# A decoder kernel on one core: the second normalization of the dense part on ScalarE

## The edit

The scale-and-shift form of the second normalization, x * rstd + shift, goes to ScalarE as four activations for each group. VectorE makes the shift, -mean * rstd, for the four batches of a group in one instruction. ScalarE does these activations at the head of its step, ahead of the two evictions. VectorE gets a wait before it overwrites a buffer of h that ScalarE may still read.

```diff
+        moe_shift = sb("moe_shift", [P, NB], scope=m_scope)
...
                 if k >= 2:
-                    G = k - 2
-                    if G >= 3:
-                        e.wait_ge(rows_out[G % 3], 16 * (G // 3))
-                        e.wait_ge(M.t2, G - 2)
-                    normalize(e, AT2[G], G, lambda i: hB[:, G % 3, i, :],
-                              lambda i: n2_t[:, G % 3, i, :]).then_inc(M.n2, 1)
+                    g = group(k - 2)
+                    e.wait_ge(N.rstd, AT2[k - 2] + 1)
+                    e.scalar_tensor_tensor(moe_shift[:, g], mv[:, g, 0], -1.0, rstd[:, g], ALU.mult,
+                                           ALU.mult).then_inc(M.n2_shift, 1)
...
                     e.wait_ge(M.prod, G + 1)
+                    if G >= 3:
+                        e.wait_ge(M.n2, G - 2)
                     e.tensor_tensor(hB[:, G % 3, :, :], bank4(2 + s), x_tok[:, group(G), :], ALU.add)
...
         def dense_scalar(e):
             for k in range(NG + 2):
+                if k >= 2:
+                    G = k - 2
+                    e.wait_ge(M.n2_shift, G + 1)
+                    if G >= 3:
+                        e.wait_ge(rows_out[G % 3], 16 * (G // 3))
+                        e.wait_ge(M.t2, G - 2)
+                    for i in range(GB):
+                        b = G * GB + i
+                        ins = e.activation(n2_t[:, G % 3, i, :], hB[:, G % 3, i, :], ACT.Identity,
+                                           scale=rstd[:, b:b + 1], bias=moe_shift[:, b:b + 1])
+                    ins.then_inc(M.n2, 1)
                 if k < NG:
                     e.wait_ge(M.t1, k + 1)
```

More of the change, by code:

```diff
@@ L1358, in build @@
                     "hot_hi1 hot_used routed xg_turned xT gate_up g wide h2 down y_out gathered0 gathered1 "
-                    "gathered2 gathered3 scattered0 scattered1 scattered2 scattered3 y_in0 y_in1 y_in2 y_in3 scaled shift mixed "
+                    "gathered2 gathered3 scattered0 scattered1 scattered2 scattered3 y_in0 y_in1 y_in2 y_in3 scaled shift n2_shift mixed "
                     "rows_out0 rows_out1 rows_out2")
```

## The program it belongs to

```python
h = x + jnp.einsum('bsh,oh->bso', _layer_norm(x, ln1_g, ln1_b), attn_w)
t = _layer_norm(h, ln2_g, ln2_b).reshape(-1, H)
logits = jnp.einsum('th,eh->te', t, gate_w)
top_vals, top_idx = jax.lax.top_k(logits, TOP_K)
...
return h + out.reshape(B, S, H)
```

## The kernel as it stood

| | before |
|---|---|
| median of 3 runs | 1348.74 us |
| lowest, highest | 1346.91, 1352.6 us |
| profiled execution: time, span | 1354.03, 1352.2 us |
| busy: PE, PEld, DVE | 1012.1, 809.1, 752.6 us |
| busy: ACT, POOL | 577.5, 616.8 us |
| granted TensorE clock, mean | 0.835 |

### Profiler output for the unedited kernel

The page is one execution under the profiler, slowest core; times in us unless marked ns, Lnnn a source line. Parts: engine busy times, 40 slices in busy tenths (PEclk is TensorE's granted clock), DMA queues, the critical chain, the costliest instruction groups (busy, mean ns, idle before and its releaser), DMA issues. The chain is left out here.

```text
span 1352.2 us, 32803 instructions
## 1 busy us (share of the span) xinstructions
PE 1012.1 (75%) x12748; PEld 809.1 (60%) x12748; DVE 752.6 (56%) x2060; ACT 577.5 (43%) x1141; POOL 616.8 (46%) x809
## 2 busy tenths in 40 slices
PE   8966788888666479999945799999999974118730
PEld 4443566665555279999934677777787753115420
DVE  3666678888687933333354834555555533752215
ACT  2334445555221067777756224555545450005410
POOL 0003455656442347777743534544555220056864
PEclk9978889999865579999975969999999996558775
DMA  9102100000001011111143000001111000002324
GB/s 390 42 1 84 48 25 25 25 25 2 2 24 39 1 32 47 47 47 50 44 131 137 23 2 3 23 21 40 40 41 40 19 18 16 1 6 41 42 32 130
DMA packets 42359, 61.01 MB, mean 45 GB/s; under 512 B 5329, under 2 KB 34516, under 8 KB 40800
## 3 DMA queue, kind: packets, MB, share of 16 engines
q1 hardware_dynamic: 31968, 45.78, 9.8%
q0 software_dynamic: 10240, 13.12, 4.6%
HBM read 44.21 MB, written 15.20 MB: 44 GB/s over the span
## 5 line engine op out<-in xcount | busy, mean ns | idle before, releaser
L986 DVE TENSOR_REDUCE x_peak<-ps 128x4 f32<-128x308 f32 x256 | 110.6, 474 | 123.6 <-PE ps L872 123.6
L697 POOL TENSOR_TENSOR x_d<-x_r,x_m 128x648 f32<-128x648 f32 x64 | 105.5, 1649 | 88.7 <-DVE x_m L560 87.6
L870 PE MATMUL ps<-x_kB,x_qT 32*128 32x256 f32 x512 | 133.3, 445 | 3.7 <-DVE x_peak L986 1.0
L896 PE MATMUL ps<-x_qT,x_kB 32*128 32x128 f32 (+1 forms) x1280 | 128.2, 317 | 6.1 <-ACT x_pT L1101 6.1
L149 POOL TENSOR_SCALAR veps<-mv 128x4 f32<-128x4 f32 x64 | 17.3, 270 | 224.9 <-DVE mv L144 224.8
L1729 DVE TENSOR_TENSOR tile_h<-tile_g,ps 128x512 f32<-128x512 f32 x72 | 49.5, 688 | 118.8 <-PE ps L1675 118.8
L1097 ACT ACTIVATE x_pT<-ps 128x512 f32<-128x512 f32 x128 | 76.3, 596 | 88.2 <-PE ps L893 87.7
L896 PEld LDWEIGHTS ps<-x_qT,x_kB 32*128 32x128 f32 (+1 forms) x1280 | 98.1, 188 | 9.4 <-ACT x_pT L1101 8.8
L648 ACT ACTIVATE x_pT<-ps 128x768 f32<-128x768 f32 x64 | 51.9, 811 | 104.1 <-PE ps L494 104.0
L1756 POOL DMA_INDIRECT moe_y<-tile_y,rt_dst x72 | 73.1, 1015 | 45.3 <-issue 30.6
L870 PEld LDWEIGHTS ps<-x_kB,x_qT 32*128 32x128 f32 x512 | 64.4, 194 | 32.6 <-issue 14.2
(11 more groups left out here) (356 smaller groups left out, 2701.1 us busy)
## 6 DMA issues: line engine op xcount, KB each, us to landing
x_ctx<-ctx_win SPq DMA_DIRECT2D x8, 768.0 KB, 4.2
x_ctx<-ctx_rep SPq DMA_DIRECT2D x8, 720.0 KB, 4.9
moe_y<-moe_y SPq DMA_DIRECT2D x16, 256.0 KB, 3.5
expert_w<-w_T SPq DMA_DIRECT2D x3, 1024.0 KB, 9.6
x_T_sb<-x_T SPq DMA_DIRECT2D x2, 1024.0 KB, 7.8
x_tok_sb<-x_tok SPq DMA_DIRECT2D x1, 2048.0 KB, 14.2
expert_w<-gate_T SPq DMA_DIRECT2D x1, 2048.0 KB, 20.6
expert_w<-up_T SPq DMA_DIRECT2D x1, 2048.0 KB, 24.7
```

Source lines behind the costliest of these rows:

```text
L697: e.tensor_tensor(c_d[:, u % 2, :, :, 0:WIN], windows(u), c_m[:, u % 2, :].unsqueeze(1).unsqueeze(3).broadcast_to([P, 3, 8, WIN]), ALU.sub ...
L870: e.matmul(to[:, :, 0:64].rearrange("p j (t k) -> p j t k", t=2), q_g, first, start=True, stop=True)
L896: e.matmul(ps[0:rows_T, 2 + g, at * S:(at + 1) * S], keys_of(a_kB[:, G % 2, i, :], g, T), a_qT[32 * g:32 * g + 32, G % 2, i * S:(i + 1) * ...
L986: e.tensor_reduce(a_peak[:, b % 2, g, 4 * att:4 * att + 4], ps[:, QUERY_BANKS[u % 3], 0:4 * SK].rearrange("p (j k) -> p j k", j=4), AX.X, ...
```

## On the chip

The edit saved 0.51% of the run time.

| | before | changed |
|---|---|---|
| median, first comparison (15 and 15 runs) | 1348.04 us | 1341.9 us |
| ratio to before, 95% interval | | 0.9949 [0.9925, 0.9974] |
| median, repeated on another occasion (17 and 12 runs) | 1349.01 us | 1343.02 us |
| ratio to before, 95% interval | | 0.9949 [0.9921, 0.9977] |
| profiled execution: time, span | 1354.03, 1352.2 us | 1344.98, 1343.2 us |

A ratio of 0.9949 is 6.9 us of 1348, with an interval from 3.5 to 10.1 us; the medians themselves differ by 6.1 and 6.0 us. The profiled execution of the kernel before took 1354.03 us, where the median is 1348.04.

What follows compares the result with a forecast made beforehand. VectorE was taken to pace the dense part, with TensorE capping the gain at some 5.5 us a period. Seven periods gain 6 us, the tail returns 0.7: 5 to 5.5 us earlier, forecast 1343.5 us, range 1339 to 1349.

Steps and rivals of the forecast that it cites:

- Main cause: Dense part, steady state: VectorE sets the pace; losing 1.11 us for 0.16 us cuts its period from 6.37 to about 5.4 us.
- TensorE as the cap: Dense part: TensorE's some 5.5 us a period caps the gain at 0.8 to 0.9 us a period.
- The tail: Dense part's end: last normalization takes 1.6 us behind a 0.16 us shift, not 1.11, giving 0.7 us back.
- ScalarE's price: Dense part: four activations take ScalarE 1.6 us; with two evictions about 3.2 us of 5.4, so not full.
- ScalarE's place ahead of the eviction: Dense part: normalizing first delays the first eviction, making each of seven periods 0.7 us longer, so 1354 us.
- Handed through to the end: Behind the dense part: serial routing comes 5 to 5.5 us earlier, so the gain should reach the end, 0.4%.

## Review

### Why the prediction was right, and where it was not

The prediction was 1343.5 us, about 5 us less than before, and the range 1339 to 1349 us. Measured were 1341.9 and 1343.0 us, ratio 0.9949 both times, 6.9 us less with an interval from 3.5 to 10.1. That lies on the edge between two of its chances, 0.63 for a change within 0.5% and 0.30 for a gain above it. The main cause of the gain is that VectorE, which set the pace of the dense part, lost an operation of 1.11 us from each step and got one of 0.16 us: the dense part went from 54.7 to 48.8 us.

**Main cause: right.** The prediction said that VectorE sets the pace of the dense part and that taking 1.11 us of normalization out of its step, for a shift of 0.16 us, shortens the step. Its step went from 6.27 to 6.38 us down to 5.32 us, and the dense part from 54.7 to 48.8 us, in two traces of each kernel. When VectorE was given the same normalization to do again, with the results still made by ScalarE, the step went back to 6.35 us and the dense part to 55.5 us. The time of the whole kernel did not go back with it: 1343.2 us, ratio 0.9962 [0.9939, 0.9985] to before. In the trace of that run the part ahead of the dense part took 371.6 in place of 379.9 us, though nothing was edited there, and a later stretch 402.6 in place of 406.7. So the cause is shown for the dense part; for the whole kernel it rests on the dense part's 5.9 us being handed through, as told below.

**TensorE as the cap: wrong step.** The prediction let VectorE's step fall to 5.4 us but let TensorE hold it at some 5.5, and so put a step's gain at 0.8 to 0.9 us. The step came out at 5.32 us, evenly, with VectorE waiting 0.4 us for products in the whole dense part; the gain in the five steady steps was 31.57 - 26.59 = 4.98 us, one microsecond each. The 5.84 us that the prediction added up were durations of groups that overlap at their joints, all at the low clock. The cap is real, but smaller and only at that clock: when the shift was moved to GpSimd, TensorE's step was 5.40 us at a granted clock of 0.50 (1.2 GHz), busy without a gap, and VectorE's period 5.27 us; where the clock was higher, the period was 4.69 us. The changed kernel came near it, with TensorE busy 7.46 of 7.50 us at a clock of 0.50 before the clock rose, so the cap was missed by little: 5.40 us a step, where VectorE's was 5.32.

**The tail: right.** It was put at 0.7 us given back. From the end of the last rstd to the last transposes it was 1.30 us before (429.45 to 430.75) and is 1.93 us now (422.98 to 424.91), so 0.63 us. Timeline of the kernel before at its tail, then of the changed kernel:

```profile
428.41 1.04 POOL L151 TENSOR_TENSOR rstd<-veps,minus_half 128x4 f32<-128x4 f32 x1
...
430.75 1.12 PE L165 MATMUL ps<-mats_sb,moe_n 128*128 128x128 f32 x4 [1.34 <-DVE moe_n L157]
```

```profile
421.94 1.04 POOL L151 TENSOR_TENSOR rstd<-veps,minus_half 128x4 f32<-128x4 f32 x1
...
423.01 0.16 DVE L1458 SCALAR_TENSOR_TENSOR moe_shift<-mv,rstd 128x4 f32<-128x4 f32 x1 [1.47 <-POOL rstd L151]
423.21 1.65 ACT L1483 ACTIVATE moe_n<-moe_hB,moe_shift,rstd 128x128 f32<-128x128 f32 x4 [1.50 <-DVE moe_shift L1458]
...
424.91 1.11 PE L165 MATMUL ps<-mats_sb,moe_n 128*128 128x128 f32 x4 [1.65 <-ACT moe_n L1483]
```

The last two steps and the tail together still gained 0.95 us, which makes 5.9.

**ScalarE's price: right.** Four activations were put at 1.6 us from the same form in the stage before, and took 1.65 us, 478 ns for one. The Trainium skill, "ScalarE: Activation LUTs", What ACT_TABLE_LOAD costs, gives 186 ns + 0.833 ns an element, 93 ns more for each per-partition operand and 93 ns of overlap between neighbours; an estimate from it for 128 elements with both operands is 479 ns for one and 1.64 us for four, and the trace agrees. The Trainium skill, the same page, Rules for kernel authors, sends multiplications and additions to VectorE rather than ScalarE. By the length of the operation the trace agrees (1.11 us for four on VectorE, 1.65 on ScalarE), but the slower engine was the better place here, because it had the time to spare.

**ScalarE's place ahead of the eviction: a worry that pointed the wrong way.** The prediction's strongest way to a slower kernel was that ScalarE, normalizing first, would delay the first eviction. The opposite order is the bad one: with the eviction first, ScalarE and TensorE worked in turns, the step was 6.81 us, the dense part 58.4 us and the kernel no faster than before (1349.5 us, ratio 1.000). Normalization first is a part of the gain, not a risk to it.

**Handed through to the end: right as far as the traces show, with an addition by position.** The routing and the experts took 250.3 us in both kernels, so all 5.9 us arrived at their end. The traces show 3.6 to 4.1 us more won in the later stretch, where the second cross-attention met a higher granted clock (0.66 against 0.51 in the 30 us in which it begins). Delaying the changed kernel by 5.9 us behind the dense part took that away again (406.1 us in place of 402.6) in one trace, of the longest of twelve executions (1353.4 us); the median of that kernel was 1346.15 us, ratio 0.9978 [0.9955, 1.0002]. Both traced executions of the kernel before also took longer than its medians (1354.0 and 1354.3 us, against 1348.0 and 1349.0). How often an execution meets the one or the other, and what decides it, stays open; the measured 6.9 us, with its interval, doesn't separate it from the 5.9 of the dense part.

### What to carry to other kernels

Where one engine's step sets the pace with hardly a wait in it, work taken off it was won one for one here, even though the other engine needs half as long again for it; count the waits of the pacing engine, not the length of the operation. Place the moved work in the other engine's in-order program by the age of its inputs: work whose inputs are from a step ago goes ahead of work that waits for this step, or the two engines take turns; here that order was worth 9.6 us of the dense part, against a gain of 5.9. And before a cap is put on another engine by adding up durations, look at whether the pacing engine ever waits for it, and at which granted clock. And compare stage by stage: a total moved by several microseconds here for reasons that lie outside the edited part.

### What the runs showed of the hardware

- One program on one core scatters: the kernel before was timed from 1338.5 to 1353.3 us in its first 15 runs. The eight traces, of six kernels, differ in two stretches that could be the source: the part ahead of the dense part took from 371.6 us (50 us of the first cross-attention at a clock of 1.00) to about 380 us (0.88 there), and the later stretch 402 or 406 us. No execution of the kernel before near 1340 us was traced, so that these make its scatter isn't shown.
- The same stretch of code can be granted more or less of the higher clock (2.4 GHz) at like engine load: with a shift of 5.9 us, a stretch that begins some 250 us later took 3.5 us longer, at a granted clock of 0.51 in place of 0.66 over 30 us of it. The Trainium skill, "TensorE: Matmul & The Clock Gate", What's actually happening, has the gate's windows running free, without a reset at the kernel's start; a scatter of one program from execution to execution fits that, but no run here shows the windows themselves.
- At a granted clock of 0.50 (1.2 GHz) eight product instructions took 1.91 to 2.08 us, at a granted clock of 1.00 (2.4 GHz) 1.16 us.
